# Moving the operand tiles of the split products to another distance, and reordering the first products

## The edit

The widths of the gap tiles are changed and one is added. So the places of Wv2, of x and what follows, of t and of A move against the tiles ahead of them. The product of cond and Wp goes from behind `rows_of_x1(0)` to a place ahead of its last third, and in iteration 0 three pieces of work change places on TensorE, ScalarE and VectorE.

```diff
-        gap_ahead_of_wv = sb("gap_ahead_of_wv", [P, 80])
+        gap_ahead_of_wv = sb("gap_ahead_of_wv", [P, 96])
         wv_h = sb("wv_h", [P, DT, VS], F32R)
         wv_l = sb("wv_l", [P, DT, VS], F32R)
-        gap_behind_wv = sb("gap_behind_wv", [P, 64])
+        gap_behind_wv = sb("gap_behind_wv", [P, 120])
...
-        gap_ahead_of_t = sb("gap_ahead_of_t", [P, 88])
+        gap_ahead_of_t = sb("gap_ahead_of_t", [P, 16])
...
         a_nat = sb("a_nat", [P, 2, ST, S])
+        gap_ahead_of_a = sb("gap_ahead_of_a", [P, 72])
...
                 if i == 0:
+                    pe.wait_ge(ld["cond"], 16)
+                    pe.wait_ge(ld["wp"], 16)
+                    vector_product(u_ps, wp_in, condT).then_inc(prep_pe["u"], 1)
                     pe.wait_ge(prep_sb["wl"], 1)
...
             rows_of_x1(0)
-            pe.wait_ge(ld["cond"], 16)
-            pe.wait_ge(ld["wp"], 16)
-            vector_product(u_ps, wp_in, condT).then_inc(prep_pe["u"], 1)
...
                 queries(i + 1)
+                if i == 0:
+                    rows_of_x1(2)
                 pe.wait_ge(vl_done, i + 1)
                 pe.wait_ge(bias_done, i + 1)
                 values(i + 1)
...
-                rows_of_x1(i + 2)
+                if i >= 1:
+                    rows_of_x1(i + 2)
...
                 if i == 0:
+                    t_high(1)
                     act.wait_ge(prep_sb["p1_columns"], 1)
                 normalise(i)
-                t_high(i + 1)
+                if i >= 1:
+                    t_high(i + 1)
...
                 denominator(i)
+                if i == 0:
+                    t_low(1)
                 blocks(i)
-                t_low(i + 1)
+                if i >= 1:
+                    t_low(i + 1)
```

## The program it belongs to

```python
x = x + gelu(cond @ Wp + bp) @ Wu + x @ We             # first residual: x1
X = concat([broadcast(cond), x], -1)
Q1, K1 = cond @ Wq1 + bq1, cond @ Wk1 + bk1            # the same for every row
Q2, K2 = x @ Wq2 + bq2, x @ Wk2 + bk2
V = X @ Wv + bv
A = softmax(Q2 @ K2.T / 16) - alpha * softmax(Q1 @ K1.T / 16)
return x + A @ V
```

## The kernel as it stood

| | before |
|---|---|
| median of 3 runs | 247.99 us (247.83 to 248.53) |
| profiled execution, its time and its span | 248.16 us, 246.3 us |
| TensorE busy (x matmuls) | 240.8 us, 98% (x2003) |
| TensorE in the stretch 30 to 235 us | busy 205.00 of 205.00 us |
| VectorE, ScalarE, GpSimd busy | 164.3, 155.5, 120.3 us |
| chain that ended last, share of TensorE | 96% |
| waits of TensorE for others, in all | 1.2 us at the start, then 0.4, 0.3 and 0.2 us |
| granted clock of TensorE | 1.00 in every stretch read |

### One profiled run, no edit

One profiled execution on the slowest core, in us unless ns is written; L12 is line 12 of the kernel. 1 busy time (PEld: TensorE's weight loads), 2 busy tenths in 40 slices (PEclk: granted clock), 3 DMA queues, 4 the chain that ended last, 5 costly groups with the idle time before them and its releaser, 6 DMA issues.

```text
span 246.3 us, 5508 instructions
## 1 busy us (share of the span) xinstructions
PE 240.8 (98%) x2003; PEld 239.2 (97%) x2003; DVE 164.3 (67%) x386; ACT 155.5 (63%) x400; POOL 120.3 (49%) x103
## 2 busy tenths in 40 slices
PE   7999999999999999999999999999999999999994
PEld 7899999999999999999999999999999999999993
DVE  3286777766676677667667766666677666667682
ACT  4545566667766666776666667756666677666773
POOL 2461466555446665444566644446665454562240
PEclk9999999999999999999999999999999999999999
DMA  7910445355554534555452544445434555433304
GB/s 208 350 48 0 132 103 159 139 168 162 170 140 148 163 109 156 158 162 169 131 166 93 160 158 153 170 132 168 122 121 165 156 170 170 130 128 107 107 3 173
DMA packets 32714, 35.26 MB, mean 143 GB/s; under 512 B 4016, under 2 KB 19632, under 8 KB 32688
## 3 DMA queue, kind: packets, MB, share of 16 engines
q1 hardware_dynamic: 32256, 34.75, 44.8%
q10 hardware_dynamic: 432, 0.17, 0.3%
HBM read 18.65 MB, written 16.25 MB: 142 GB/s over the span
## 4 chain that ended last, share of the span: by engine, by line
PE 96%; DMA 1%; DVE 1%; issue 0%; SPq 0%; DVEq 0%
PE o_ps L291 36%; PE v_ps L291 19%; PE t_ps L291 19%; PE s_ps L291 19%; PE o_ps L285 1%; DMA we_in<-in_we_rows 1%; PE v_ps L458 1%; PE s_ps L285 1%; DVE w_l L701 0%; DVE x_l L694 0%; PE v_ps L370 0%; DVE w_h L691 0%; DVE o_sb L827 0%; PE t_ps L360 0%; DVE a_h L817 0%
## 5 line engine op out<-in xcount | busy, mean ns | idle before, releaser
L252 POOL TENSOR_TENSOR a_l<-a_keys,a_h 128x512 fp32r<-128x512 f32 x30 | 38.7, 1290 | 95.8 <-ACT a_h L546 92.7
L551 ACT ACTIVATE e_nat<-s_ps,exp_bias 128x256 f32<-128x256 f32 x64 | 29.8, 469 | 65.0 <-DVE exp_bias L674 65.0
L264 POOL TENSOR_TENSOR x_h<-x_col,zeros 128x512 fp32r<-128x512 f32 x31 | 40.2, 1297 | 14.8 <-PE o_ps L291 7.4
L660 DVE STREAM_TRANSPOSE a_blocks<-a_cut 128x512 f32<-128x512 f32 x30 | 21.4, 712 | 34.9 <-ACT a_cut L561 34.9
L266 POOL TENSOR_TENSOR x_l<-x_col,x_h 128x512 fp32r<-128x512 f32 x31 | 39.9, 1288 | 2.4
L561 ACT ACTIVATE a_cut<-e_nat,neg_alpha_p,r_den 128x256 f32<-128x256 f32 x60 | 32.8, 594 | 7.1 <-DVE r_den L678 7.1
L640 DVE SCALAR_TENSOR_TENSOR x_l<-o_ps,rT,x_h 128x256 fp32r<-128x256 f32 x64 | 28.0, 479 | 13.4 <-ACT x_h L531 13.4
L531 ACT ACTIVATE x_h<-o_ps,rT 128x256 fp32r<-128x256 f32 x64 | 26.9, 472 | 3.3 <-PE o_ps L291 1.4
L647 DVE SCALAR_TENSOR_TENSOR t_l<-t_ps,h0T,t_h 128x256 fp32r<-128x256 f32 x64 | 28.0, 480 | 0.6 <-ACT t_h L537 0.2
L537 ACT ACTIVATE t_h<-t_ps,h0T 128x256 fp32r<-128x256 f32 x64 | 26.1, 458 | 1.4 <-PE t_ps L291 1.4
L291 PE MATMUL v_ps<-wv_h,x_h 128*128 128x258 f32 x128 | 26.1, 285 | 0.1
(11 more groups left out here) (114 smaller groups left out, 520.1 us busy)
## 6 DMA issues: line engine op xcount, KB each, us to landing
x_col<-in_x_columns SPq DMA_DIRECT2D x32, 256.0 KB, 3.1
out<-o_sb SPq DMA_DIRECT2D x31, 256.0 KB, 3.3
a_dram<-a_blocks SPq DMA_DIRECT2D x30, 256.0 KB, 2.0
a_keys<-a_dram SPq DMA_DIRECT2D x120, 64.0 KB, 2.0
wv_in<-in_wv_rows SPq DMA_DIRECT2D x2, 256.0 KB, 5.4
wk2T_in<-in_wk_columns SPq DMA_DIRECT2D x1, 257.0 KB, 4.8
we_in<-in_we_rows SPq DMA_DIRECT2D x1, 256.0 KB, 3.1
wp_in<-in_wp_rows SPq DMA_DIRECT2D x1, 256.0 KB, 4.0
```

The lines of the kernel that those rows point to most:

```text
L252: nc.gpsimd.tensor_tensor(a_l[:, i % 2].rearrange("p k (s b j) -> p (k s) b j", s=ST, b=QB), keys_of(i), a_h[:, i % 2].bitcast(F32).rearra ...
L264: nc.gpsimd.tensor_tensor(x_h[:, j % 2], x_col[:, j % NX], zeros[:], ALU.add).then_inc(xh_done, 1)
L551: last = activation(e_nat[:, s, :], s_ps[:, s, :], ACT.Exp, bias=exp_bias[:, s:s + 1], accum_out=den[:, s:s + 1])
```

## Forecast, written ahead of the run

The prediction took TensorE to bound the kernel: 247.99 us less about 0.9 us from the ramp gives 247.1 at unchanged pitch, and a slight lean to a better pitch gives 246.8 us, range 243.0 to 248.9.

## Measured

New time over old: 0.9823, so faster.

The kernel takes 243.65 us (median of 4 runs, 243.43 to 243.81) against 247.91 us (4 runs, 247.70 to 248.53): a ratio of 0.9823, 95% interval 0.9804 to 0.9843. It is 4.3 us faster, where 1.2 us was forecast (247.99 to 246.8).

What follows compares the result with a forecast made beforehand.

Steps and rivals of the forecast that it cites:

- TensorE bounds the kernel: TensorE busy all the time between 30 and 235 us, so only matmul pitch or idle time in the ramp moves the end.
- the distance's term: All five kinds' moving tile goes from 160 to 448 bytes ahead, modulo 512; cost unknown, slight lean to a better pitch.
- The exchange rate given: Each ns of matmul pitch, over 1,920 matmuls, is worth 1.9 us.
- The direction: Whole kernel: faster by over 0.3% at chance 0.60, within 0.3% at 0.22, slower at 0.18.
- the ramp's 0.9 us: Filling TensorE's idle time in the ramp should bring about 0.9 us to the end: 247.1 us with an unchanged pitch.
- V's extra 3 ns: V's matmuls take 120.8 ns against 117.7; two extra columns explain 0.9 ns, so a few ns may depend on placement.
- two gaps in the ramp, 0.66 and 0.27 us: Cond's product hides 0.66 us before w_l comes; x1 of batch 2 fills 0.27 us ahead of V in iteration 0.
- nothing idles later: TensorE has no idle time after the ramp's gaps, so about 0.9 us should reach the end.
- The way to a slower kernel: Reads at 448 bytes collide more, pitch rises 1 ns: 1.9 us lost against 0.9 saved gives 249.0 us; slower 0.18.

## Review

### Why the prediction was right in its direction and wrong in its size

The main cause of the 4.3 us is that the operand tiles stand at another distance from each other, so that TensorE's matmuls follow each other faster. The distance meant is the start of the moving tile less that of the stationary one, modulo 512 bytes: 160 before and 448 after, in all five kinds of products. With the tiles moved and the ramp left as it was, the time ratio was 0.9826 (0.9776 to 0.9877) against 0.9823 for the whole change (by the medians, 3.6 of the 4.3 us), and a steady batch took 6.93 us in place of 7.10. With the ramp reordered and the tiles left, the ratio was 0.9981 (0.9954 to 1.0009) and the batch stayed at 7.10 us. Moving all operand tiles on by 32 bytes together left the batch at 6.93 us and the time at 243.61 us; setting all five distances to 480 or 384 in place of 448 gave 7.12 and 7.16 us a batch and 247.42 and 248.60 us. So it is a relative place. That it is the one of moving to stationary tile fits every kernel measured, but other tiles moved along, and no run rules them out one by one.

- **TensorE bounds the kernel.** Right: it was busy 199.73 of 200 us after the change too, and the time followed its pitch.
- **The size of the distance's term.** This is the step that failed. No row of the kernel before showed what a distance costs, so the prediction took the pitch as unchanged (247.1 us by the ramp alone), leant "slightly" to a better one, and its 246.8 us puts 0.3 us on it. The measured pitch, the mean time from one matmul's start to the next, fell from 118.3 to 115.5 ns (6.93 us over 60), by 2.8 ns. The exchange rate given, 1.9 us for each ns, was right: 2.8 ns would be 5.3 us. Of these 4.0 us show up between the queries of batch 3 and the last queries, where another 0.34 us went into a wait for the low part of A; the rest was not taken apart. The range of 243.0 to 248.9 us held the result near its end.
- **The direction** was in part luck. "Faster" rested on the ramp's 0.9 us and on a lean to a better pitch for which no row spoke. With all five distances at 384 the same reasoning would have held, and that kernel took 248.60 us against 247.93 us for the kernel before, run beside it.
- **V as the place to look.** The prediction took V's extra 3 ns as a hint that placement acts there. V is the one kind that did not get faster: 1.45 us at 160 and at 448. Its distance counts all the same, for what comes behind it: with V alone put back to 160, x1 and the scores took 1.41 us each in place of 1.38 and 1.36, and the batch 6.99 us. With V two columns narrower they did the same, with every distance at 448, so a kind's own distance does not settle its pitch.
- **The ramp's 0.9 us.** The prediction read two gaps in the ramp, 0.66 and 0.27 us, had them filled, and let the sum reach the end since "nothing idles later". The sum is about right, though not its steps. In the kernel with the new ramp and all distances at 480, TensorE reached the queries of batch 2 1.19 us earlier, lost 0.32 us of it up to the queries of batch 3, so something does idle later, and was 0.87 us ahead there. In the profiled execution of the whole change only 0.23 us were left at that point. There one transfer of A back from DRAM landed 3.5 us after its issue (2.0 us at most in that stretch before), ScalarE waited 0.48 us for it, and mix of batch 0 had to wait for A's low part. With the ramp reordered alone the lead was 0.49 us and then 0.15 us at these two places, in an execution whose first products ran slow, so that the first gap wasn't there to be filled. The interval of that kernel's runs reaches from 1.1 us faster to 0.2 us slower than before, so what the ramp is worth in the median is not settled.
- **The way to a slower kernel** was a pitch 1 ns worse at 448. Distances of 384 and 480 show that this way is real: 7.16 and 7.12 us a batch are worse than the 7.10 us at 160, at 384 by 1.0 ns a matmul. The price given for it, 249.0 us, lay outside the range given, which ended at 248.9.

What stays open is the mechanism: no run shows what in TensorE or in the memory makes 448 good and 480 bad. One kind, x1, went at the quick pace of 113 ns at a distance of 192 as well, in a kernel with mixed distances, so 448 does not stand alone; the other multiples of 32 were not tried one by one. Nor is it shown why V never becomes quick, or why the slow pace lasts through x1 and the scores at 448 in some kernels and ends after four matmuls of x1 in others.

### What to carry to other kernels

Where TensorE is full and a weight load goes with every matmul, the relative place of the two operands in SBUF was here a tuning knob of some 2% that costs only unused bytes: write down the address of each operand modulo 512, set one distance for all products, and time several in steps of 32 bytes, on the whole sequence and not on one product, since the pace of one product can carry over into the next. In a ramp, follow a lead up to the first result that makes a round trip (here A by way of DRAM) before it is counted, and compare more than one execution: one late transfer, or a slow start of TensorE, took most of the lead away in one execution and left it in others.

### What the runs showed of the hardware

At a distance of 448 bytes modulo 512 a 256-column float32r matmul with its own weight load recurred every 113.3 ns (t, 1.36 us over 12), at 160 every 117.1 ns (1.405 us), at 384 every 119.2 ns (1.43 us); 32 bytes more than 448 were enough to lose it (118.3 ns at 480, 1.42 us). The Trainium skill, page "TensorE: Matmul & The Clock Gate", section "Back-to-back issue gap", gives 262 cycles for 256 columns in its isolated case, at 2.4 GHz about 109 ns (an estimate from that figure); every kind here is above it, and by an amount that the placement changes. The Trainium skill, same page, section "Step-by-step: what each phase is for", tells of two independent read ports for the streaming operand and for the weights; in these runs the relative place of the tiles still made up to 6 ns a matmul (113.3 to 119.2 ns).

A pace can outlast the kind that it began in: with V at 160 and the rest at 448, the 24 matmuls of x1 and the scores behind V ran at 117.8 ns (1.41 us over 12), and the quick pace of 113 ns came back only with mix.

The first products of the ramp ran at 213 ns from start to start, 1.2 columns per ns, where 113 to 117 ns came later, for a time that differs between executions: none of x1's products in the kernel before, the first four after the change, the first eight with the ramp reordered alone. So the first four matmuls of x1 took 0.56 us from start to start in the kernel before (4.99 to 5.55 us) and 0.97 us after (5.00 to 5.97). The granted clock reads 1.00, the level of 2.4 GHz, in both stretches, so the rows don't say what sets this pace. In the profiled execution after the change it moved all that follows by 0.4 us, nearly half of what the reordered ramp was to bring.
